# An embedding gather with table scans: field 20's gathers spread among other chunks, and the order of copied tiles and of the last chunk changed

### Which function is being tuned?

```python
ue = user_emb[user_ids]
ie = item_emb[item_ids]
se = jax.vmap(lambda t, idx: t[idx], in_axes=(0, 1), out_axes=1)(sparse_tables, sparse_features)
se = se.reshape(se.shape[0], -1)
concat = jnp.concatenate([ue, ie, se], axis=-1)
h = jax.nn.relu(concat @ W1 + b1)
raw = h @ W2 + b2
return jax.nn.sigmoid(raw)
```

### What was edited?

The 18 gathers of chunk 11 no longer stand last: two go behind the gathers of each of chunks 1 to 9, one behind the first and one behind the third quad. The quads of chunk 11 may therefore be turned inside the scan, each behind the scan tile by which its copied tiles are counted as done; the tiles are copied in another order. The part that is cut into single tiles is now the last quad of chunk 10, which has two gathered fields. A slice of a table, except of the last table, is loaded by one DMA for all 128 partitions in place of two or three. In the tail, each single tile's turn and the carrying over of its sums stand ahead of the heads.

```diff
 
 
 SINGLE_FIELD = 21
-SP_TILES, ACT_TILES = 7, 5
+SP_COPIES = [(t, 0, P) for t in (4, 5, 8, 9, 12, 2, 3)]
+ACT_COPIES = [(t, 0, P) for t in (6, 7, 10, 11, 13)]
 SP_ROWS, ACT_ROWS = 16, 8
 
 
...
 SLOTS = 16
 FIRST_SCANNED = 0
 SCANNED = 5
-BLOCKS = [(0, t) for t in range(LAST_TILES, LAST_TILES + SP_TILES + ACT_TILES)]
+BLOCKS = [(0, t) for t in sorted({t for t, _, _ in SP_COPIES + ACT_COPIES})]
 
 
 def rec_mlp(nc, user_ids, item_ids, sparse_ids, user_emb, item_emb, sparse_tables, W1, b1, W2, b2,
...
                 if (f, t) not in scan_at and (f, t) not in singles]
 
 
+    single_chunk = (SINGLE_FIELD + 2) // per_chunk
+    final = kept_from - 1
+    assert single_chunk == kept_from
     parts = [(c, q * TOGETHER, TOGETHER) for c in range(chunks) for q in range(quads)]
-    final = max(n for n, part in enumerate(parts) if gathers_for(*part))
-    parts[final:final + 1] = [(parts[final][0], parts[final][1] + t, 1) for t in range(TOGETHER)]
-    ready, count = [], 0
+    last = parts.index((final, tiles - TOGETHER, TOGETHER))
+    parts[last:last + 1] = [(final, t, 1) for t in range(tiles - TOGETHER, tiles)]
+    gathers, apart = [], [(single_chunk, f, t) for f, t in gathers_for(single_chunk, 0, tiles)]
     for part in parts:
-        count += len(gathers_for(*part))
+        if part[0] < single_chunk:
+            gathers += [(part[0], f, t) for f, t in gathers_for(*part)]
+            if part[0] > 0 and part[1] // TOGETHER % 2 == 0 and apart:
+                gathers.append(apart.pop(0))
+    assert not apart
+    def rows_of(copies):
+        return sum(end - first for _, first, end in copies)
+    def single_behind(t):
+        behind = 0
+        for copies, beside in ((SP_COPIES, copied_beside), (ACT_COPIES, copy_beside[-1])):
+            for n, (of, _, _) in enumerate(copies):
+                if of == t:
+                    behind = max(behind, 2 + beside * rows_of(copies[:n + 1]) // rows_of(copies))
+        return behind
+    ready = []
+    for part in parts:
+        count = max([gathers.index((part[0], f, t)) + 1 for f, t in gathers_for(*part)], default=0)
         behind = max(scans_for(*part), default=-1) + 1
-        if part[0] == (SINGLE_FIELD + 2) // per_chunk:
-            behind = max(behind, copy_beside[-1] + 1)
-        ready.append((GATHER_LEAD_US + GATHER_US * count if gathers_for(*part) else 0.0, behind, part))
+        if part[0] == single_chunk:
+            behind = max([behind] + [single_behind(t) for t in range(part[1], part[1] + part[2]) if (SINGLE_FIELD, t) in singles])
+        ready.append((GATHER_LEAD_US + GATHER_US * count if count else 0.0, behind, part))
     jobs, after = [], [[] for _ in scan]
     now = SCAN_LEAD_US
     for n in range(len(scan)):
...
             at = (f + 2) % per_chunk * emb
             return x_of((f + 2) // per_chunk)[:, t, at:at + emb]
 
-        def load_parts(k):
-            rows = min(REACH, in_last - k * REACH)
+        def load_parts(i):
+            if SCANS[i // SLICES] < fields - 1:
+                return [(0, P, REACH)]
+            rows = min(REACH, in_last - i % SLICES * REACH)
             if rows == REACH:
                 return [(0, SPREAD, REACH), (SPREAD, P, REACH)]
             return [(0, SPREAD, REACH), (SPREAD, P - 1, REACH)] + [(P - 1, P, rows)] * (rows > 0)
...
 
             nc.gpsimd.memset(table[LOADS - 1][P - 32:, in_last % REACH * emb:], 0.0).then_inc(tail_clear, 1)
             pool.wait_ge(pair_rows_ready, 1)
-            for n, (c, first, count) in enumerate(parts):
-                q = first // TOGETHER
-                if n == quads:
+            for n, (c, f, t) in enumerate(gathers):
+                q = t // TOGETHER
+                if c > 0 and gathers[n - 1][0] == 0:
                     pool.wait_ge(field_rows_ready, 1)
-                if RING <= c < kept_from:
-                    pool.wait_ge(turned, job_at[c - RING, first] + 1)
-                if count == 1:
-                    done = gathered_last[first % TOGETHER]
+                if RING <= c < kept_from and (c, t) != (gathers[n - 1][0], gathers[n - 1][2]) and (t % TOGETHER == 0 or job_at[c - RING, t] != job_at[c - RING, t - 1]):
+                    pool.wait_ge(turned, job_at[c - RING, t] + 1)
+                if job_at[c, t] in alone:
+                    done = gathered_last[t % TOGETHER]
                 else:
                     done = gathered[c % RING][q] if c < kept_from else gathered_kept[c - kept_from][q]
-                for f, t in gathers_for(c, first, count):
-                    if c == 0:
-                        gather((user_emb, item_emb)[f + 2], 0, pair_rows[:, f + 2, t:t + 1], place(f, t), done)
-                    else:
-                        gather(sparse_rows, f * sparse_vocab * emb, field_rows[:, t, f:f + 1], place(f, t), done)
+                if c == 0:
+                    gather((user_emb, item_emb)[f + 2], 0, pair_rows[:, f + 2, t:t + 1], place(f, t), done)
+                else:
+                    gather(sparse_rows, f * sparse_vocab * emb, field_rows[:, t, f:f + 1], place(f, t), done)
 
         @block.vector
         def _(dve):
...
                 else:
                     if j == alone[0]:
                         multiply(j - 1)
+                    turn(j)
+                    carry_over(j)
+                    if j == alone[0]:
                         for i in (j - 2, j - 1):
                             for q in finish_behind.get(i, []):
                                 if q != last_quad:
                                     head(q * TOGETHER, TOGETHER)
-                        carry_over(j)
-                        carry_over(j + 1)
-                        carry_over(j + 2)
-                        carry_over(j + 3)
-                    turn(j)
                     if j > alone[0]:
                         head(jobs[j - 1][1], 1)
                     multiply(j)
```

More of the change, by code:

```diff
@@ L85, in rec_mlp @@
     singles = [(SINGLE_FIELD, t) for _, t in BLOCKS]
+    assert [t for _, t in singles] == list(range(LAST_TILES, LAST_TILES + len(singles)))
     split_at = {(a - 1) * tiles + (4 + 2 * k if k < SLICES - 1 else tiles - 1): a * SLICES + k for a in range(1, tables) for k in range(SLICES)}
@@ L266, in loaded @@
         def loaded(i):
-            return sum(len(load_parts(m % SLICES)) for m in range(i % LOADS, i + 1, LOADS)) * DMA_INC
+            return sum(len(load_parts(m)) for m in range(i % LOADS, i + 1, LOADS)) * DMA_INC
         def banks_of(n):
@@ L303, in rec_mlp, with row_copies @@
         all_rows = sparse_tables.bitcast(U8).rearrange("f v e -> (f v e)")
-        single_offsets = relu_h[0:1, singles[0][1] * P:(singles[-1][1] + 1) * P].bitcast(I32)
-        def row_copies(queue, which, at, count):
+        single_from = singles[0][1]
+        single_offsets = relu_h[0:1, single_from * P:(single_from + len(singles)) * P].bitcast(I32)
+        def row_copies(queue, which, copies, at, count):
+            n = max(n for n in range(len(copies)) if rows_of(copies[:n]) <= at)
+            t, first, _ = copies[n]
+            first += at - rows_of(copies[:n])
+            at = (t - single_from) * P + first
             _, starts = nc.values_load_multi_w_load_instructions(
@@ L311, in row_copies @@
                 skip_runtime_bounds_check_because="VectorE has put them between the first and the last row")
-            for n, start in enumerate(starts, at):
-                t, p = singles[n // P][1], n % P
+            for p, start in enumerate(starts, first):
                 queue.dma_start(place(SINGLE_FIELD, t)[p:p + 1, :].bitcast(U8),
@@ L323, in _ @@
             sp.dma_start(eye[:], ident).then_inc(eye_loaded, DMA_INC)
-            shares = P * SP_TILES // SP_ROWS
+            shares = rows_of(SP_COPIES) // SP_ROWS
             done = 0
@@ L331, in _ @@
                     sp.wait_ge(tail_clear, 1)
-                for first, end, rows in load_parts(i % SLICES):
+                for first, end, rows in load_parts(i):
                     sp.dma_start(table[i % LOADS][first:end, :rows * emb], table_rows(i, first, end, rows)).then_inc(table_loaded[i % LOADS], DMA_INC)
@@ L347, in _ @@
                     for n in range(done, end):
-                        row_copies(sp, mybir.EngineType.SP, n * SP_ROWS, SP_ROWS)
+                        row_copies(sp, mybir.EngineType.SP, SP_COPIES, n * SP_ROWS, SP_ROWS)
                     done = end
@@ L571, in _ @@
                 split(i, 0)
-            copies = P * ACT_TILES // ACT_ROWS
+            copies = rows_of(ACT_COPIES) // ACT_ROWS
             for n in range(len(scan)):
@@ L581, in _ @@
                         act.wait_ge(offsets_ready, DMA_INC)
-                        row_copies(act, mybir.EngineType.Activation, P * SP_TILES + at * ACT_ROWS, ACT_ROWS)
+                        row_copies(act, mybir.EngineType.Activation, ACT_COPIES, at * ACT_ROWS, ACT_ROWS)
             for j in after[len(scan) - 1]:
```

### What did one profiled run look like?

How to read it: one execution, slowest core, us unless ns; L and a number is a source line. 1 busy time by engine, 2 the same in 40 slices (tenths; PEclk the granted TensorE clock), 3 DMA queues, 4 the chain that set the end, 5 groups by cost and what they waited for, 6 DMA issues and landing times.

```text
span 482.6 us, 9425 instructions
## 1 busy us (share of the span) xinstructions
PE 470.2 (97%) x2304; PEld 405.7 (84%) x2304; DVE 302.3 (63%) x354; ACT 103.5 (21%) x176; POOL 350.9 (73%) x375
## 2 busy tenths in 40 slices
PE   7999999999999999999999999999999999999966
PEld 3888888888888888888888888888888888888835
DVE  5887766657655676566556775667646765666410
ACT  4811211221011212121102121112010221222023
POOL 5777777777777777777777777777777777777750
PEclk9999999999999999999999999999999999999988
DMA  7983445345423444444334543334535443333680
GB/s 177 219 191 29 66 65 66 33 64 104 67 29 30 63 68 65 68 66 69 66 28 34 98 53 43 66 68 66 67 27 66 68 59 36 28 29 26 24 25 2
DMA packets 23689, 30.40 MB, mean 63 GB/s; under 512 B 11177, under 2 KB 13249, under 8 KB 23634
## 3 DMA queue, kind: packets, MB, share of 16 engines
q0 software_dynamic: 11840, 12.15, 31.8%
q1 hardware_dynamic: 10202, 17.25, 13.3%
q10 hardware_dynamic: 1592, 0.39, 0.4%
HBM read 29.75 MB, written 0.01 MB: 62 GB/s over the span
## 4 chain that ended last, share of the span: by engine, by line
POOL 71%; issue 23%; PE 2%; DMA 2%; ACT 1%; POOLq 0%; DVE 0%; ACTq 0%
POOL x L358 69%; POOL x_kept L358 2%; DMA x_kept<-L_rec_sparse_tables_dram,field_rows 1%; PE h_ps L692 1%; PE spread_ps L701 1%; ACT relu_h L565 0%; DMA pair_ids<-in_r_user_ids_dram 0%; POOLq L152 0%; PE pick_ps L671 0%; PE xt_ps L671 0%; PE h_ps L683 0%; PE pick_ps L692 0%; PE pick_ps L683 0%; ACT y L597 0%; ACT xt L559 0%
## 5 line engine op out<-in xcount | busy, mean ns | idle before, releaser
L358 POOL DMA_INDIRECT x<-L_rec_sparse_tables_dram,field_rows x320 | 302.0, 944 | 97.7 <-issue 97.7
L615 PE MATMUL pick_ps<-high,mask 128*128 128x448 f32 x896 | 331.7, 371 | 1.0 <-DVE picked L418 0.7
L615 PE MATMUL pick_ps<-low,mask 128*128 128x448 f32 x896 | 327.9, 366 | 1.0 <-DVE low L397 1.0
L418 DVE TENSOR_TENSOR picked<-pick_ps,one_hot 128x448 f32<-128x448 f32 x128 | 120.5, 944 | 130.2 <-PE pick_ps L615 130.1
L615 PEld LDWEIGHTS pick_ps<-high,mask 128*128 128x128 f32 x896 | 168.4, 188 | 15.0 <-ACT high L540 1.5
L615 PEld LDWEIGHTS pick_ps<-low,mask 128*128 128x128 f32 x896 | 168.7, 188 | 14.1 <-DVE low L397 2.0
L559 ACT COPY xt<-xt_ps 128x512 f32<-128x512 f32 (+1 forms) x56 | 32.2, 575 | 301.1 <-PE xt_ps L671 190.9
L426 DVE TENSOR_REDUCE x_kept<-picked 128x64 f32<-128x896 f32 x66 | 71.4, 1085 | 2.2
L406 DVE TENSOR_TENSOR mask<-spread_ps,held 128x896 fp32r<-128x896 f32 x65 | 70.1, 1080 | 0.0
L692 PE MATMUL h_ps<-xt,w 128*128 128x512 f32 (+1 forms) x116 | 60.9, 609 | 0.0
L397 DVE TENSOR_TENSOR low<-xt_ps,high 128x448 fp32r<-128x448 f32 x65 | 40.1, 617 | 23.0 <-ACT xt_ps L551 23.0
(11 more groups left out here) (56 smaller groups left out, 79.8 us busy)
## 6 DMA issues: line engine op xcount, KB each, us to landing
x_kept<-L_rec_sparse_tables_dram SPq DMA_DIRECT2D x896, 0.2 KB
table<-L_rec_sparse_tables_dram SPq DMA_DIRECT2D x35, 392.0 KB
x_kept<-L_rec_sparse_tables_dram ACTq DMA_DIRECT2D x640, 0.2 KB
x<-L_rec_sparse_tables_dram,field_rows POOLq DMA_INDIRECT x320
table<-L_rec_sparse_tables_dram SPq DMA_DIRECT2D x20, 52.5 KB
w<-in_L_rec_W_dram SPq DMA_DIRECT2D x1, 896.0 KB, 9.4
table<-L_rec_sparse_tables_dram SPq DMA_DIRECT2D x15, 56.0 KB
x_kept<-L_rec_sparse_tables_dram,field_rows POOLq DMA_INDIRECT x18, 5.6
```

The costliest lines, as they stand in the source:

```text
L358: nc.gpsimd.indirect_dma_start(out=to, out_offset=None, in_=source, in_offset=bass.IndirectOffsetOnAxis(ap=rows, axis=0), element_offset=o ...
L418: nc.vector.tensor_tensor(picked[n % 2][:, :, s].rearrange("p e s -> p s e"), banks_of(n)[k][:, :half].rearrange("p (s e) -> p s e", e=emb ...
L615: return nc.tensor.matmul(banks_of(n)[b][:, :half], mask[n % MASKS][:, k, :], part[i % PARTS][:, b * half:(b + 1) * half], start=(k == 0 a ...
```

### How fast was the old version?

| what | value |
|---|---|
| median of 3 runs | 483.84 us (483.65 to 484.54) |
| profiled execution, own time | 484.45 us |
| its span in the profile | 482.6 us |
| TensorE (PE) busy | 470.2 us, 97% |
| VectorE (DVE) busy | 302.3 us, 63% |
| GpSimd (POOL) busy | 350.9 us, 73% |
| chain that ended last | POOL 71%, issue 23%, PE 2%, DMA 2% |
| last gather issued at | 465.86 us |

### Faster or slower?

Faster: a run takes 0.89% less time than it did.

| | before | after |
|---|---|---|
| median of 4 runs | 483.75 us | 479.58 us (479.11 to 479.86) |
| ratio after to before | | 0.9911, 95% interval 0.9894 to 0.9928 |
| profiled execution's own time | 484.45 us | 479.54 us |
| its span | 482.6 us | 477.7 us |
| last product of the scan stage starts at | 458.64 us | 458.01 us |

The account below looks back on a forecast made before the run. The end was taken to be set by what is left after the scan on TensorE; gains of 2.98 (wait), 0.6 (quad), 1.3 (clock) and 0.6 us (tile's turn), together 5.5 us, gave 478.4 us, range 476.2 to 481.3.

Parts of the forecast that it names:

- Slow landing comes from repeated rows: Last 18 gathers: clamped field 20 ids mostly ask for one row, keeping DMA engines busy 0.89 against 0.36; argued, not measured.
- The wait goes: Behind the scan: TensorE's 2.98 us idle for chunk 11's third quad vanishes, as the corresponding gather is issued two places earlier.
- One quad moves from the tail into the scan: Tail to scan: one quad costs TensorE 1.39 us in the scan and frees about 2 us behind it, gaining 0.6 us.
- The low clock goes with the wait: After the wait: granted clock was 0.67 for 4 us; without the gap about 1.3 us returns.
- The first single tile's turn ahead of the heads: In the tail: the first single tile's turn, placed before the heads, hides about 0.6 us of its move.
- Loads and copies touch nothing that is waited for: Table slices and tile copies: single load per slice and other copy order touch nothing waited for; no gain booked.
- the stall feared for chunk 11's quads in the scan: In the scan: quads wait for unlanded row copies, stalling some 7 us and ending at 485.5 us; chance of slower 0.05.

### Why was the prediction right in its time, and where its sum was off?

The forecast was 478.4 us (476.2 to 481.3); 479.58 us was measured. The gain forecast was 5.5 us: 3.0 from a wait that goes, 0.6 from a quad that moves into the scan, 1.3 from the clock and 0.6 from the tail's order. 4.2 us came.

**The main cause.** Behind the scan TensorE stood idle for 2.98 us, waiting for the last gather of the third quad of chunk 11, which took 6.70 us to land. After the change it waits for no gather, and the new order of the tail takes another 1.9 us out of TensorE's line. With the tail's old order put back into the changed kernel, the stretch from the scan's last product to the end was 21.55 us, against 23.96 us before the change and 19.69 us after it. So 2.4 us come with the gathers' new places (the 3 us wait, less what a moved low clock takes back; the new loads and copies are in it, and nothing was seen to wait for them) and 1.9 us with the order. Those stretches are from single profiled executions. The medians agree in size: with the old order put back the kernel was 2.1 us faster than the kernel before in its own group (482.88 and 484.95 us), the whole change 4.2 us (479.58 and 483.75). The other way round the shares are less sure: the new order alone, in the kernel before, gave 1.7 us by the medians, but 0.13 us in its one profiled stretch, where the single tiles ran at the low clock.

**Slow landing comes from repeated rows: right, and shown.** The prediction argued that field 20's clamped ids make one gather after another ask for the same row. With only the rows of the last 18 gathers changed, at the same place and into the same tile, their landing fell from a median of 5.6 to 2.5 us, the DMA engines' share from 0.89 to 0.14, the 3 us wait was gone, and the kernel took 480.94 us in place of 484.95. The other way round, the changed kernel with one clamped row for its last 18 gathers had a landing of 6.1 us. The Trainium skill ("DMA: Bandwidth & Descriptors", section "Latency and other measured facts") puts the access time of device memory at 0.2 us on average and 2 us at high load. No run here shows that time by itself, and load in bytes is not what differs: 23 GB/s with the slow landing, 26 with the fast.

**The wait goes: right, and for two reasons, each nearly enough.** Fast landing alone took it away (the kernel before with only the rows changed). The earlier place alone left 0.2 of the 3 us: with slow landing put back into the changed kernel, which took 480.54 us, the third quad's last gather was issued 2.0 us ahead of the scan's last product, in the kernel before 0.27 us ahead. Putting field 20's gathers singly among the others is not needed for it: as one block just ahead of chunk 10 they took up to 6.2 us to land, at a DMA share of 0.89, where nothing waited for them, and the kernel took 479.77 us.

**One quad moves from the tail into the scan, worth 0.6 us: wrong.** As many quads stand behind the scan as before: in both timelines four turns of a whole quad follow the scan's last product. Three quads of chunk 11 moved into the scan, and the last one of chunk 12 and the last two of chunk 10 moved out of it. Nothing was gained by it. The cost that was set against the gain, 1.39 us for a quad's turn and product, is not in the rows that it was read from; in the chain of the kernel after the two take 0.86 and 0.44 us.

**The low clock goes with the wait, worth 1.3 us: it came back, and was lost again.** In the kernel before, TensorE's granted clock fell to 0.50 (1.2 GHz) behind the idle 2.98 us, from 465 to 469 us, and the single tiles ran at 1.00 (2.4 GHz), 1.23 us apart. With only the rows changed, the time from the third quad's turn to the first single tile's product fell from 9.56 to 8.28 us, the 1.3 us of the forecast. But then the single tiles ran at 0.50, and from there to the end it took 9.34 in place of 7.60 us. In the kernel after, too, the clock fell at 469.3 us, worked out from 0.65 in that microsecond, and stayed at 0.50 to the end, with the single tiles 1.74 us apart: 1.5 us more for the three steps between four of them. Ahead of the fall TensorE idled 0.51 us between heads and 0.14 us in the microsecond from 469 us. That the low clock moved is shown, not why it falls there: with the same jobs behind the scan it fell 11.3 us behind the scan's last product in the kernel after and 12.1 us in the one with field 20's gathers in a block. Three of the ten runs with only the rows changed took 479.0 us at a mean granted clock of 0.996 or 0.997; the other seven, at 0.986 to 0.991, took 480.40 to 483.79 us. So in some runs the forecast may have held. The Trainium skill ("TensorE: Matmul & The Clock Gate", section "What's actually happening") says that the clock has just these two levels, set by how busy the engine has lately been; the trace agrees on the levels, with 1.00 and 0.50 and only windows across a change in between.

**The first single tile's turn ahead of the heads, worth 0.6 us: too small.** The new order is worth 1.9 us in that stretch. The prediction counted the hidden move of one tile and left out the small products that carry the sums of the last quad over, one for each of its tiles. In the old order all four stand in TensorE's line ahead of the first single tile, with the tile's turn and move behind them: with the old order put back into the changed kernel that took 1.6 us (470.01 to 471.61). In the new one the first stands in the wait ahead of the last heads, and the other three stand between the single tiles, where TensorE waited 0.30 us a tile for ScalarE; the tiles are 1.74 us apart either way.

**Loads and copies touch nothing that is waited for: no wait for them was seen.** Between 60 and 458 us TensorE shows no wait at all in the kernel after, so the stall feared for chunk 11's quads in the scan did not come. The loads alone were put back: 480.37 us, within the scatter. No run puts back the order of the copies alone.

**Luck in the sum.** That the time came out within the range owes something to errors that cancel: the 0.6 us for the quad did not come, the 1.3 us of the clock were more than lost again, and the order gave 1.3 us more than was booked for it.

### What carries over to other kernels?

Look at a slow DMA's addresses before its size: indices clamped to one row made gathers land more than twice as late at the same bytes and the same pace of issue, and it was enough to read other rows, or to put them where nothing waits. When a tail alternates between two engines, put independent work (here the carryings-over) into the waits rather than in a block ahead of them. When a wait is taken away, do not book the clock it cost as a gain until a trace shows where the clock falls next. And before two profiles are set side by side, look at the mean granted clock of each and of the runs without a profile.

### What did the runs show of the hardware?

Gathers of 128 rows of 256 bytes, issued every 1.25 us, kept the 16 DMA engines busy for a share of 0.14 when their rows were spread, 0.38 when two fields with mostly clamped ids alternated, and 0.89 to 0.95 in the later part of a run of gathers that read one such field again and again; landing took 2.5, 3.3 and 4.5 to 6.1 us (medians, the last over four kernels). Within such a run it grew, in the kernel before from a median of 3.9 us over the first six gathers to 6.7 over the last nine. That it depends on whether gather after gather asks for one and the same row is shown; where in the memory or the engines the requests queue is not.

The beginning of the scan scattered by 1.3 us over the profiles of the eight kernels (27.22 to 28.50 us), in an order that no edit explains; each has one profile, so what of it is the kernel's and what the run's is not told apart.
